# Feed-forward loop: rounding of the next batch split around the second residual, an adapter product with 64 stationary columns, and separate instruction lists for the last steps

**Profile.** How to read it: one execution, slowest core, us unless ns; L and a number is a source line. 1 busy time by engine, 2 the same in 40 slices (tenths; PEclk the granted TensorE clock), 3 DMA queues, 4 the chain that set the end, 5 groups by cost and what they waited for, 6 DMA issues and landing times.

```text
span 1460.5 us, 24178 instructions
## 1 busy us (share of the span) xinstructions
PE 1391.1 (95%) x8122; PEld 1201.3 (82%) x8130; DVE 1149.7 (79%) x2776; ACT 943.8 (65%) x2344; POOL 639.3 (44%) x725
## 2 busy tenths in 40 slices
PE   5899999999999999999999999999899997999986
PEld 4688888888888888888888888888787655888875
DVE  7888887888888788888878878889799676777742
ACT  5777787878777777877777878787666523322220
POOL 5545554645464436544653545464432122232210
PEclk9999999999999999999999999999999999999997
DMA  4311211111121112011211121111013251111000
GB/s 147 133 37 30 73 59 30 60 50 64 32 73 30 58 30 73 30 66 37 73 59 30 32 70 59 37 59 37 15 30 113 112 185 47 44 52 66 21 10 15
DMA packets 25501, 83.09 MB, mean 57 GB/s; under 512 B 7185, under 2 KB 8081, under 8 KB 21153
## 3 DMA queue, kind: packets, MB, share of 16 engines
q0 software_dynamic: 13600, 42.48, 9.1%
q1 hardware_dynamic: 11152, 38.90, 7.6%
q10 hardware_dynamic: 624, 0.15, 0.0%
HBM read 79.41 MB, written 2.10 MB: 56 GB/s over the span
## 4 chain that ended last, share of the span: by engine, by line
PE 75%; DVE 13%; ACT 5%; issue 4%; POOL 1%; DMA 1%; SPq 0%; DVEq 0%; POOLq 0%; ACTq 0%
PE M L1559 16%; PE O L1614 13%; PE S L1579 13%; PE M L1814 10%; PE T L1601 8%; PE S L1559 7%; PE T L1902 2%; DVE pT L1072 2%; PE T L1891 1%; DVE prob L1082 1%; PE T L1559 1%; ACT pT L697 1%; PE S L1566 1%; PE T L1620 1%; PE T L1566 1%
## 5 line engine op out<-in xcount | busy, mean ns | idle before, releaser
L544 POOL DMA_INDIRECT kv_raw<-in_kv,rows x256 | 267.4, 1044 | 126.0 <-issue 63.7
L1082 DVE CUSTOM_DVE_ANT_0 prob<-S,mask,rms 128x640 f32<-128x640 f32 x256 | 225.6, 881 | 107.6 <-PE S L1579 104.9
L1579 PE MATMUL S<-kT,qT 128*128 128x320 f32 x1536 | 274.0, 314 | 2.0 <-DVE qT L1405 1.8
L1579 PEld LDWEIGHTS S<-kT,qT 128*128 128x128 f32 x1536 | 242.1, 189 | 20.5 <-DVE qT L1405 2.9
L1614 PE MATMUL O<-pT,vc 128*128 128x512 f32 x768 | 242.9, 424 | 7.4 <-DVE pT L1072 7.0
L611 POOL TENSOR_TENSOR vc<-kv_raw,vc 128x512 fp32r<-128x512 f32 x64 | 83.0, 1298 | 379.5 <-ACT vc L869 379.5
L697 ACT ACTIVATE pT<-T 128x512 fp32r<-128x512 f32 x320 | 187.2, 585 | 94.4 <-PE T L1601 94.3
L1072 DVE TENSOR_TENSOR pT<-T,pT 128x512 fp32r<-128x512 f32 x320 | 219.5, 686 | 25.1 <-ACT pT L697 24.1
L722 ACT ACTIVATE prob<-prob,nbias 128x640 f32<-128x640 f32 x256 | 211.6, 826 | 26.3 <-DVE nbias L1082 19.3
L1814 PE MATMUL M<-wq,xT 128*128 128x512 f32 x768 | 204.2, 413 | 17.7 <-DVE wq L1013 12.7
L1601 PE MATMUL T<-ident,prob 128*128 128x128 f32 x1280 | 192.8, 274 | 2.2 <-DVE prob L1096 2.2
(11 more groups left out here) (291 smaller groups left out, 2347.2 us busy)
## 6 DMA issues: line engine op xcount, KB each, us to landing
wq_raw<-in_wq SPq DMA_DIRECT2D x8, 1024.0 KB, 4.9
wo_raw<-in_wo SPq DMA_DIRECT2D x8, 1024.0 KB, 4.9
wkv_raw<-in_wkv SPq DMA_DIRECT2D x8, 512.0 KB, 3.4
kv_raw<-in_kv,rows POOLq DMA_INDIRECT x256, 3.0
w_raw<-in_w SPq DMA_DIRECT2D x2, 1024.0 KB, 7.0
res<-in_x SPq DMA_DIRECT2D x8, 256.0 KB, 3.3
we_raw<-in_we SPq DMA_DIRECT2D x2, 1024.0 KB, 6.1
out_x<-osb SPq DMA_DIRECT2D x8, 256.0 KB, 2.8
```

The source lines that it names most:

```text
L544: pool.indirect_dma_start(kv_raw[:, n.par, t, :], None, io["kv"], bass.IndirectOffsetOnAxis(ap=rows[:, n.c, t:t + 1], axis=0))\
L1082: dve.tensor_tensor_reduce(prob[:, n.par, h, :].rearrange("p (a k) -> p a k", a=2), S[:, h % 2, :, 0:HALF], mask[:, n.c, :].rearrange("p ( ...
L1579: ins = pe.matmul(S[:, h % 2, half, 0:HALF], qT[:, a, h * P:(h + 1) * P], kT[:, b, half * HALF:(half + 1) * HALF], start=(a == 0 and b == ...
```

**Starting point.**

| what | value |
|---|---|
| median of 3 runs | 1465.62 us |
| profiled execution, its own time | 1462.35 us |
| its span in the profile | 1460.5 us |
| TensorE matmul busy | 1391.1 us (95%) |
| VectorE busy | 1149.7 us (79%) |
| ScalarE busy | 943.8 us (65%) |
| GpSimd busy | 639.3 us (44%) |
| from 1200 to 1250 us: PE busy, granted clock | 41.45 us, 0.93 |
| from 1300 to 1350 us: PE busy, granted clock | 48.88 us, 1.00 |
| from 1350 to 1400 us: PE busy, granted clock | 49.50 us, 1.00 |
| from 1400 to 1461 us: PE busy, granted clock | 45.66 us, 0.86 |

**Task.**

```python
...
x = x + _L0_ffn_ref(_L0_cond_ref(...), weight, bias)      # attention, then an fp8 (e4m3) linear layer
x = x + _L1_ffn_ref(_L1_cond_ref(x, ids, weight), ...)    # weight per batch, then 64 experts of rank 8, top 16
x = x + _L2_ffn_ref(_L2_cond_ref(x, ids, ...), ...)       # linear + adapter of rank 16, then 16 experts of rank 64, top 2
x = x + _L3_ffn_ref(_L3_cond_ref(x, A, B, ids), ...)      # adapter of rank 16, then linear + Fourier update
...
def quantize_mx(x2d):                                     # 32-element blocks, power-of-two scale
    xb = x2d.reshape(M, K // BLOCK, BLOCK)
    amax = jnp.max(jnp.abs(xb), axis=-1)
    exp = jnp.floor(jnp.log2(jnp.maximum(amax, 1e-38))) - EMAX_E4M3
    scale = jnp.exp2(jnp.clip(exp, -127.0, 127.0))
    q = jnp.clip(xb / scale[..., None], -E4M3_MAX, E4M3_MAX).astype(jnp.float8_e4m3fn)
...
def _L2_cond_ref(x, adapter_mapping, W, b, lora_As, lora_Bs):
    base_out = jnp.einsum('bti,oi->bto', x, W) + b
    A, Bm = lora_As[adapter_mapping], lora_Bs[adapter_mapping]
    lora_h = jnp.einsum('bti,bir->btr', x, A)
    lora_out = jnp.einsum('btr,bro->bto', lora_h, Bm)
    return base_out + lora_out * SCALING
...
def _L2_ffn_ref(x, base_w, base_b, A, B, router_w):
    base_out = jnp.einsum('bsi,oi->bso', x, base_w) + base_b
    res_hidden = jnp.einsum('bsi,ri->bsr', x, A)
    probs = jax.nn.softmax(jnp.einsum('bsi,ei->bse', x, router_w), axis=-1)
    topw, topi = jax.lax.top_k(probs, TOP_K)
    combine = ...
    delta = jnp.einsum('bse,bsr,eor->bso', combine, res_hidden, B)
    return base_out + delta * SCALING
...
```

**Patch.** It has four parts.
- VectorE: of the rounding of batch s+1 the first three operations (`q_first`) are issued ahead of `b_x2`, the other three (`q_rest`) behind it.
- The second adapter: its down product has 64 stationary columns instead of 128, those of the four batches to which the batch belongs (`quad`), and `hb` is written and read on 64 partitions. TensorE's `b_wx` issues the product with `wx` ahead of the wait for `hb`.
- The first steps: ScalarE's `we_hi(0)` and `we_hi(1)` are issued ahead of the loop, VectorE's `we_lo(0)` one place and `l3b_lo` several places elsewhere. Since the order of high halves now differs from that of low halves, there are two lists of names.
- The last three steps have their own lists on ScalarE, VectorE and TensorE. The mix of a batch is handed over in two halves, each with its own count, and the last two batches use the banks `turned` and `lin` for it in place of `mix0` and `mix1`.

```diff
@@ -242,12 +242,18 @@
...
 
-WEIGHTS = ("wc0", "wr", "wa", "wc1", "wc2", "wc3", "wx", "la", "lb", "wb", "we0", "we1", "ag", "l3b")
-
-
-def part(name):
-
-    return WEIGHTS.index(name) + 1
+HIGH_ORDER = ("wc0", "wr", "wa", "wc1", "wc2", "wc3", "wx", "la", "lb", "we0", "wb", "we1", "ag", "l3b")
+LOW_ORDER = ("wc0", "wr", "wa", "wc1", "wc2", "wc3", "wx", "la", "lb", "wb", "we0", "we1", "ag", "l3b")
+
+
+def high_part(name):
+
+    return HIGH_ORDER.index(name) + 1
+
+
+def low_part(name):
+
+    return LOW_ORDER.index(name) + 1
 
...
@@ -422,6 +428,9 @@
...
         slot = lambda b: b % INFLIGHT
+        HALF_P = P // 2
+        quad = lambda b: slice(b // 4 * HALF_P, (b // 4 + 1) * HALF_P)
+        mix_bank = lambda b, half: ([turned, lin] if b >= NB - 2 else [mix0, mix1])[half]
 
...
@@ -828,7 +837,7 @@
...
             def b_lora(b):
                 act.wait_ge(f.h_done, b + 1)
-                act.activation(hb[:, 0, :], up[:, 0:P], ACT.Copy, scale=sel2[:, b:b + 1]).then_inc(f.h_hi, 1)
+                act.activation(hb[quad(b), 0, :], up[0:HALF_P, 0:P], ACT.Copy, scale=sel2[0:HALF_P, b % 4:b % 4 + 1]).then_inc(f.h_hi, 1)
 
...
@@ -836,10 +845,10 @@
...
             def c_mix(b):
-                act.wait_ge(f.mix_t, b + 1)
                 act.wait_ge(f.d_done, b)
-                act.activation(pt[:, 0, 0:KC, :], in_chunks(mix0), ACT.Copy)
-                act.activation(pt[:, 0, KC:EK, :], in_chunks(mix1), ACT.Copy).then_inc(f.mix_hi, 1)
+                for half in range(2):
+                    act.wait_ge(f.mix_t, 2 * b + half + 1)
+                    act.activation(pt[:, 0, half * KC:(half + 1) * KC, :], in_chunks(mix_bank(b, half)), ACT.Copy).then_inc(f.mix_hi, 1)
 
...
@@ -950,9 +959,11 @@
...
             w1_hi(1)
+            we_hi(0)
             a_quantised(1)
             wb_hi()
-            for s in range(1, NB + 3):
+            we_hi(1)
+            for s in range(1, NB):
                 a, b, c, d = s, s - 1, s - 2, s - 3
...
@@ -970,14 +981,10 @@
...
                     w1_hi(a + 1)
-                if s == 1:
-                    we_hi(0)
                 if a < NB:
...
                     b_x2(b)
-                if s == 1:
-                    we_hi(1)
                 if a < NB:
...
@@ -990,6 +997,18 @@
...
                     c_exp(b)
+
+            d_lora(NB - 3)
+            b_gated(NB - 1)
+            c_mix(NB - 2)
+            b_x2(NB - 1)
+            b_lora(NB - 1)
+            d_x3(NB - 2)
+            c_exp(NB - 1)
+            d_lora(NB - 2)
+            c_mix(NB - 1)
+            d_x3(NB - 1)
+            d_lora(NB - 1)
 
...
@@ -1131,12 +1150,15 @@
...
 
-            def quantise_round(s1, s2, e, out, width):
-
-                scale = e[:, 2, 0:width // 32]
+            def round_first(s1, s2):
                 link(dve.tensor_scalar(word(s2), word(s1), 0x7F800000, None, ALU.bitwise_and))
...
                 link(dve.tensor_tensor(s1, s1, s2, ALU.add))
+
+            def quantise_round(s1, s2, e, out, width):
+
+                scale = e[:, 2, 0:width // 32]
+                round_first(s1, s2)
                 link(dve.tensor_tensor(s1, s1, s2, ALU.subtract))
...
@@ -1262,6 +1284,17 @@
...
                 quantise_round(qa[:, :], qb[:, :], eq, dq[:, b % 2, :], HID).then_inc(f.dq_done, 1)
+
+            def q_first():
+                round_first(qa[:, :], qb[:, :])
+
+            def q_rest(b):
+                if b >= 2:
+                    dve.wait_ge(f.res1, b - 1)
+                link(dve.tensor_tensor(qa[:, :], qa[:, :], qb[:, :], ALU.subtract))
+                link(dve.tensor_scalar(qa[:, :], qa[:, :], 448.0, -448.0, ALU.min, ALU.max))
+                dve.tensor_tensor(blocks(dq[:, b % 2, :]), blocks(qa[:, :]), spread(eq[:, 2, 0:HID // 32], HID), ALU.mult)\
+                    .then_inc(f.dq_done, 1)
 
...
@@ -1326,8 +1359,8 @@
...
             def b_lora(b):
                 dve.wait_ge(f.h_hi, b + 1)
-                dve.scalar_tensor_tensor(out=hb[:, 1, :], in0=up[:, 0:P], scalar=sel2[:, b:b + 1],
-                                         in1=hb[:, 0, :].bitcast(F32), op0=ALU.mult, op1=ALU.subtract).then_inc(f.h_lo, 1)
+                dve.scalar_tensor_tensor(out=hb[quad(b), 1, :], in0=up[0:HALF_P, 0:P], scalar=sel2[0:HALF_P, b % 4:b % 4 + 1],
+                                         in1=hb[quad(b), 0, :].bitcast(F32), op0=ALU.mult, op1=ALU.subtract).then_inc(f.h_lo, 1)
 
...
@@ -1360,16 +1393,15 @@
             def c_spread(b):
...
                 if b:
-                    dve.wait_ge(f.mix_t, b)
+                    dve.wait_ge(f.mix_t, 2 * b)
                 dve.tensor_tensor(msb.rearrange("p (e r) -> p e r", r=RK2),
...
             def c_mix(b):
-                dve.wait_ge(f.mix_hi, b + 1)
-                dve.tensor_tensor(pt[:, 1, 0:KC, :], in_chunks(mix0), pt[:, 0, 0:KC, :].bitcast(F32), ALU.subtract)
-                dve.tensor_tensor(pt[:, 1, KC:EK, :], in_chunks(mix1), pt[:, 0, KC:EK, :].bitcast(F32), ALU.subtract)\
-                    .then_inc(f.mix_lo, 1)
+                for half in range(2):
+                    dve.wait_ge(f.mix_hi, 2 * b + half + 1)
+                    lo(pt[:, 1, half * KC:(half + 1) * KC, :], in_chunks(mix_bank(b, half)), pt[:, 0, half * KC:(half + 1) * KC, :], f.mix_lo)
 
...
@@ -1507,8 +1539,6 @@
...
                     a_lin0(a)
-                if s == 2:
-                    l3b_lo()
                 if 0 <= c < NB:
...
@@ -1523,18 +1553,22 @@
...
                     q_scale(a + 1)
+                if s == 1:
+                    we_lo(0)
                 if 0 <= c < NB:
                     c_mix(c)
-                if s == 1:
-                    we_lo(0)
                 if 0 <= b < NB:
...
                     a_y(a)
+                if a + 1 < NB:
+                    q_first()
                 if 0 <= b < NB:
...
                 if a + 1 < NB:
-                    q_round(a + 1)
+                    q_rest(a + 1)
+                if s == 2:
+                    l3b_lo()
                 if s == 1:
...
@@ -1547,6 +1581,29 @@
...
                     c_logits(b)
+
+            d_x3(NB - 3)
+            c_top(NB - 2)
+            d_lora(NB - 3)
+            c_spread(NB - 2)
+            b_gated(NB - 1)
+            c_mix(NB - 2)
+            d_out(NB - 3)
+            b_res(NB - 1)
+            b_x2(NB - 1)
+            d_res(NB - 2)
+            b_lora(NB - 1)
+            c_logits(NB - 1)
+            d_x3(NB - 2)
+            c_top(NB - 1)
+            c_spread(NB - 1)
+            d_lora(NB - 2)
+            c_mix(NB - 1)
+            d_out(NB - 2)
+            d_res(NB - 1)
+            d_x3(NB - 1)
+            d_lora(NB - 1)
+            d_out(NB - 1)
 
...
@@ -1683,50 +1740,57 @@
...
             def b_la(b):
...
                 pe.wait_ge(f.x2_lo, b + 1)
-                product(up[:, 0:P], lambda a, k: la[:, a, k, :], lambda a, k: xb[:, a, k, :], KC).then_inc(f.h_done, 1)
+                product(up[0:HALF_P, 0:P], lambda a, k: la[:, a, k, quad(b)], lambda a, k: xb[:, a, k, :], KC).then_inc(f.h_done, 1)
 
             def b_wx(b):
...
-                    pe.wait_ge(f.low, part("lb"))
-
+                    pe.wait_ge(f.low, low_part("lb"))
+
+                product(up_t[:, 0:NX], lambda a, k: xb[:, a, k, :], lambda a, k: wx[:, a, k, :], KC, last=False)
                 pe.wait_ge(f.h_lo, b + 1)
-                product(up_t[:, 0:NX], lambda a, k: xb[:, a, k, :], lambda a, k: wx[:, a, k, :], KC, last=False)
-                product(up_t[:, 0:NX], lambda a, k: hb[:, a, :], lambda a, k: lbx[:, a, :], 1, first=False).then_inc(f.lx_done, 1)
+                product(up_t[:, 0:NX], lambda a, k: hb[quad(b), a, :], lambda a, k: lbx[quad(b), a, :], 1, first=False).then_inc(f.lx_done, 1)
 
             def c_wc(b):
...
                 product(dbank, lambda a, k: xb[:, a, k, :], lambda a, k: wc[:, a, k, :], KC, last=False)
-                product(dbank, lambda a, k: hb[:, a, :], lambda a, k: lbc[:, a, :], 1, first=False, last=False).then_inc(f.wc_done, 1)
+                product(dbank, lambda a, k: hb[quad(b), a, :], lambda a, k: lbc[quad(b), a, :], 1, first=False, last=False).then_inc(f.wc_done, 1)
 
             def c_mix(b):
...
                 pe.wait_ge(f.mix_done, b + 1)
-                pe.wait_ge(f.out_sb, b)
-                turn(mix0, msb[:, 0:HID], KC, None)
-                turn(mix1, msb[:, HID:2 * HID], KC, f.mix_t)
+                if b == NB - 2:
+                    pe.wait_ge(f.y_lo, NB)
+                    pe.wait_ge(f.e1_bias, NB)
+                elif 0 < b < NB - 2:
+                    pe.wait_ge(f.out_sb, b)
+                for half in range(2):
+                    turn(mix_bank(b, half), msb[:, half * HID:(half + 1) * HID], KC, f.mix_t)
 
             def c_we_first(b):
...
-                    pe.wait_ge(f.low, part("we1"))
-                pe.wait_ge(f.mix_lo, b + 1)
+                    pe.wait_ge(f.low, low_part("we1"))
+                pe.wait_ge(f.mix_lo, 2 * b + 1)
```

(73 more changed lines are left out.)

**Predicted.** TensorE was taken as the limit in the feed-forward loop; 2.0 + 6.5 + 9.4 = 17.9 us gave 1447.7, and one smaller wait brought it to 1446.5 us, 8 in 10 between 1441.5 and 1452.5.

**Outcome.** New time over old: 0.9848, so faster.

The changed kernel takes 1444.07 us (median of 3 runs, 1442.04 to 1444.15) against 1465.62 us: the ratio is 0.9848, with a 95% interval from 0.9825 to 0.987, about 21.5 us less. Timed again on another occasion, 1464.59 us became 1444.68 us, ratio 0.9864 (0.9849 to 0.9878), 19.9 us less. The profiled execution took 1444.15 us, its span is 1442.4 us, so the two profiles differ by 18.1 us; that is less than 21.5 because the profiled execution of the kernel before (1462.35 us) lay 3.3 us under its median.

What follows compares the result with a forecast made beforehand.

Steps and rivals of the forecast that it cites:

- The split rounding: Feed-forward loop: moving three rounding operations removes TensorE's 0.33 us wait for the third residual, about 0.33 x 6 = 2.0 us.
- The end: Last three steps: own lists fill TensorE's idle gaps, 6.8 us, and last 24 expert matmuls gain 2.6 us; 9.4 us together.
- clock term: Last 24 expert matmuls: idle leaves them at 8.56 us, where twelve took 2.99 at full clock; another 2.6 us to gain.
- one smaller wait of the same kind: A wait that the profile rows leave out; counting it brings the likeliest time from 1447.7 to 1446.5 us.
- The opening: First steps: TensorE's 4.26 us wait for adapter activations and VectorE's 1.90 and 0.69 us at the l3b split; 6.5 of 6.85 counted.
- The way to the other side: Moved rounding operations hold up the second residual's split by 3 us a step, 21 us in seven steps: 1469 us; slower 0.02.
- The 64 columns: Second adapter's down product: 64 stationary columns change no moving size and are worth nothing.

**Why the prediction was right in the sum, and where it missed.**

**The main cause.** The kernel became 21.5 us faster (1465.62 to 1444.07 us; 18.1 us between the profiled executions) because TensorE stands idle less, and works less at the slow clock, at both ends of the feed-forward loop: in the profiles 10.5 of the 18.1 us lie in the last three steps, 5.9 ahead of the first full step, and 1.7 in the five full steps between. With the last three steps run by the shared lists and old banks again, all else as changed, the kernel took 1451.87 us, 7.2 us more than the 1444.68 of the changed kernel timed again. With the splits of the expert weights and of the third layer's weights, and the `wx` product, back in their old places it took 1451.63 us, 7.0 us more. The split rounding keeps the steps between from giving this back: without it they took 11.4 us longer.

**The end: right in its waits and its slow matmuls, but its clock term does not hang on the order alone.** The prediction listed four waits of 1.48, 1.41, 1.41 and 2.50 us, and 2.6 us that the last 24 expert matmuls lost to the slow clock, 9.4 us in all. The waits became 0, 0, 0 and 0.34 us, the matmuls went from 8.56 to 5.73 us at a granted clock of 1.00 instead of 0.64, and the stretch became 10.5 us shorter. The "one smaller wait of the same kind", for which 1.2 us were added, was there: 0.94 us, now 0.35. Two changes of the slow clock that were not forecast nearly cancel: twelve expert matmuls went from 4.57 to 3.01 us, and the last product of the third layer from 1.55 to 2.73. With the shared lists back, the last 24 matmuls stayed at 5.73 us and only 7.7 of the 10.5 us were lost. The other 2.8 came without the order; by the traces they are the mix handed over in halves (its wait 1.04 us instead of 2.50) and slow clock that fell elsewhere.

**The opening: right in its sum, not in its parts.** It was forecast at 6.5 us and gave 5.9 in the profiles, and 7.0 in the run without it. The sum took the wait for the adapter activations, 4.26 us, as gone, and added 2.59 us of VectorE's own time at the split of the third layer's weights. TensorE's wait fell by 2.8 us only, to 1.48. Its wait behind that split was 2.09 us and is gone. The rest is clock, which the sum left out: the product with `wx`, at a granted clock of 0.50 before, takes 1.51 us instead of 2.75, while the `wc` product of step 2 takes 4.62 us where it took 2.97. That these parts came near 6.5 together is in part luck.

**The split rounding: the effect that was named, its worth mis-sized.** The prediction gave it the wait that it could see, 0.33 us in six steps, 2.0 us; the wait stood in five steps, 0.51 us once and 0.33 us four times. The five full steps did shorten by 1.7 us, but that is what the rounding gives less what the adapter part costs: with the adapter at 128 columns they took 140.40 us, 2.9 less than the 143.27 before. Part of it is a second small wait, of up to 0.3 us a step, for the adapter activations ahead of the `wx` product. And with the rounding alone put back in one piece the changed kernel took 1457.60 us, 12.9 us more. The term took the rest of the kernel as fixed. The other parts bring TensorE to the third residual earlier, VectorE's chain (11.1 us from the second residual to the third, where TensorE now needs 10.3) then sets the step, the wait grows to 0.8 to 1.0 us in most steps, and behind each such wait the granted clock stands at 0.58 to 0.64 for about 2 us. The wait costs 1.0 us and the slow clock 1.3, so that a step takes 30.6 us instead of 28.3. The Trainium skill, "TensorE: Matmul & The Clock Gate", section "What's actually happening", says that the half rate is the default and that activity releases it; the trace agrees in that each slow stretch told here stands behind idle time of TensorE. The size of one wait does not settle it: 0.33 us in a full step brought no drop and about 1 us did, but in the last steps of the kernel before the clock stayed at 1.00 behind a wait of 1.48 us, and the same two waits of 0.23 and 0.56 us ahead of the `wc` product of the last batch but one left that product at 2.98 us in the changed kernel and at 4.87 us, at a granted clock of 0.55, in the one with the rounding in one piece.

**The way to the other side: it began, and there was room.** The prediction feared that the three rounding operations ahead of the second residual's split would overrun. They did. VectorE's timeline of a step after the change:

```profile
1300.23 1.00 DVE L1154 TENSOR_SCALAR qb<-qa 128x512 int32<-128x512 int32 x1
1301.26 1.38 DVE L1155 TENSOR_SCALAR qb<-qb 128x512 f32<-128x512 f32 x1
1302.68 1.65 DVE L1156 TENSOR_TENSOR qa<-qa,qb 128x512 f32<-128x512 f32 x1
1304.36 0.69 DVE L1123 TENSOR_TENSOR xb<-M,xb 128x512 fp32r<-128x512 f32 x1
```

They last 4.1 us, from 1300.23 to the split at 1304.36, which starts 2.8 us after the transposes that feed it (1301.56), where it was 1.26 us in the kernel before. The product that needs it starts at 1306.10, 1.05 us after the split has ended (1305.05). So the split comes 1.5 us later than before, and there was room for about 2.6. The prediction priced an overrun of 3 us a step as if each of the 3 were paid, and left this room out: by an estimate from these numbers it would have cost about 0.4 us a step. No run had a longer overrun.

**The 64 columns: wrong.** The prediction said that they change no moving size and are worth nothing. The product itself became shorter: its twelve matmuls go from 1.45 to 0.88 us, and its weight loads from 191 ns each to 134; that with only 128 moving columns the loads set the pace is read from that. Yet on the whole the part costs time. Its result lies on 64 partitions, and the products that contract over these 64 rows delay the matmuls around them: from `wc` to the matmuls behind `ag` a step needs 4.63 us instead of 4.21, and the weight loads of the product with the 64 rows stand 2.0 us idle in five steps instead of 0.6. With the adapter back at 128 columns the kernel took 1441.25 us, 3.4 us less than the changed one; with 64 columns but the up products over 128 rows, half of them zeros, 1442.61 us. In the five full steps the two effects come apart: the narrow product gains 1.0 us (140.40 to 139.37) and the 64 rows cost 2.2 (139.37 to 141.60). This wrong step hid in the sum, as did the mis-sized one.

**The parts do not add.** Taken back one at a time, the end, the opening and the rounding cost 7.2, 7.0 and 12.9 us and the columns gain 3.4, in sum 23.6 against the 19.9 us between the kernels before and after when they were timed again. By the traces the rounding is worth its 12.9 only because the other parts bring TensorE forward. What it is worth alone in the kernel before was not measured, nor were the 2.8 us of the halves.

**What to carry to other kernels.**

When a change has several parts, price each wait again as it will be when the other parts are in: a part that only removes 0.33 us today may be what keeps a faster neighbour from waiting, and a wait that grows to about 1 us can take the clock with it (here it cost 1.3 us more behind it). Look first at the ends of a software pipeline, where shared lists leave stages out and the engine idles between what remains; a list of its own that puts the older batch's products into the gaps of the newer one was worth 7 us here. Before a product is narrowed, look at what its result does to the products behind it: stationary columns saved in one can leave fewer contraction rows in the next, and here the next lost more than the first won.

**What the runs showed of the hardware that was not expected.**

- A product with few moving columns can be paced by its weight loads: with 128 moving columns, halving the stationary columns took the mean start-to-start of its matmuls from about 107 to 60 ns (1.29 and 0.72 us for twelve).
- Three matmuls with 64 contraction rows between matmuls with 128 took 0.89 us to their follower instead of 0.68, and the three behind them 0.80 instead of 0.68, at the full clock. The Trainium skill, "TensorE: Matmul & The Clock Gate", section "Why this matters for your kernels", gives a single matmul with few rows the same time as a full one; here it was no shorter, and the change of rows cost time beyond that.
- VectorE operations with all their data in SBUF took longer while GpSimd was at work. After the change the rounding operations take 1.38 and 1.65 us while GpSimd splits weights, as its timeline shows:

```profile
1298.40 5.38 POOL L594 TENSOR_TENSOR w<-raw,w 128x512 fp32r<-128x512 f32 x4 [12.84 <-ACT w L741]
1303.75 1.74 POOL L608 TENSOR_TENSOR res<-res,bias 128x512 f32<-128x512 f32 x1
```

  With the rounding in one piece, most of it runs while GpSimd only issues a gather or rests, and the same two take 0.43 and 0.69 us:

```profile
1310.30 0.43 DVE L1155 TENSOR_SCALAR qb<-qb 128x512 f32<-128x512 f32 x1
1310.76 0.69 DVE L1156 TENSOR_TENSOR qa<-qa,qb 128x512 f32<-128x512 f32 x1
```

  That agrees with the Trainium skill, "SBUF — State Buffer", section "SBUF: two separate sides", by which GpSimd and those VectorE instructions that have two inputs in SBUF or run in a two-port mode share a pair of ports, and one of them holds it for a whole instruction. In the trace the split at 1304.36, with one of its two inputs in PSUM, kept its 0.69 us while GpSimd was at work. Moving work to an idle stretch of VectorE moved it into GpSimd's busy one.
